# Four gated layers on eight cores: the state-space input block of layer three merged into its attention block

### Which function is being tuned?

```python
h = _layernorm(x, ln_g, ln_b)                    # state-space branch
x, z = jnp.split(h @ Win, 2, axis=-1)
x = silu(sum(xp[:, k:k + L, :] * Wconv[:, k] for k in range(4)) + bconv)
dbc = x @ Wx
dt = softplus(dbc[..., :4] @ Wdt + bdt)
dA, dBx = exp(dt * -exp(Alog)), dt * B * x
h_t = dA_t * h_{t-1} + dBx_t ; y_t = sum_n h_t * C_t      # 16 states, forward and backward
s = gelu(concat((y + Dp * x) * silu(z) @ Wout) + x)
for i in range(6):                               # gate network
    x = attn_layer(shift_tokens(x), Wqkv[i], q_scale[i], k_scale[i], Wo[i]) + x
    x = ffn_layer(shift_tokens(x), ln_g[i], ln_b[i], W1[i], b1[i], W2[i], b2[i]) + x
```

### What does the change do?

`mamba_input_stage` is gone as a block. Its operations stand as `m_...` operations in the slots of `l2_ffn_stage`, in slots -6 to 3, on the same engines; slots run from -8. There are no new tiles for its data but small ones: it uses buffers that this block needs only later (weight slot 1 of wqkv, wo and w1, the scan's own dA, rows, dBx, hs) and PSUM banks 4, 5 and 6. Waits guard this: weights of block 1 are loaded only behind dt*x and the start of ysum, the first `scores`, `turn` and `pv` wait for the last state-space reader of their bank. SP loads the state-space parameters first, then the constants, then with no wait the first weights; the gates and the B and C rows are stored behind `move_values(0)`, and the first `spread_rows` behind these stores. kT is cleared in its first 32 columns only. The TensorE, VectorE, ScalarE and POOL slots have a new cyclic order, and the scans, their decays and sums run one tile later.

```diff
-def mamba_input_stage(g, mb):
...
+        m_zs = part(spare_w, 0, [P, 2, SEQ])
+        m_xc = part(spare_w, 2 * SEQ, [P, 2, SEQ])
+        m_soft = part(spare_w, 4 * SEQ, [P, 2, SEQ])
+        m_hn = part(spare_w, 4 * SEQ, [P, NT, D])
+        m_hT = part(spare_o, 0, [P, SEQ])
+        m_win = part(spare_o, SEQ, [P, 2, P])
+        m_win1 = part(w1[:, 1], 0, [P, 2, P])
...
+        m_xp = part(mb.dA[:].rearrange("p a b -> p (a b)"), 0, [P, 2, SEQ + 2 * PAD])
...
         def all_tiles(slot):
-            for m in range(-3, M + 4):
+            for m in range(-8, M + 4):
                 slot(m)
...
+                    sp.dma_start(dst, src).then_inc(m_loaded, 16)
+            sp.dma_start(m_ln[:], g.w["L2_attn_ln"]).then_inc(m_loaded, 16)
+            sp.dma_start(band_f[:], g.c["band"]).then_inc(const_loaded, 16)
             sp.dma_start(rope[:], g.c["rope"]).then_inc(const_loaded, 16)
...
+            sp.wait_ge(pad_ready, 1)
+            move_values(0)
+            sp.wait_ge(m_zs_ready, 2)
+            sp.dma_start(mb.gates, m_zs).then_inc(m_stored, 16)
+            for u in range(2):
+                sp.wait_ge(m_low_ready, u + 1)
+                sp.dma_start(mb.bc[u].rearrange("c n t -> (c n) t"), m_low[2 * STATES:4 * STATES, u]).then_inc(m_stored, 16)
+            sp.wait_ge(m_stored, 48)
             for s in range(mb.ROWS):
                 mb.spread_rows(sp, s)
             for m in range(M):
                 d, t = m // TILES, m % TILES
-                move_values(m)
+                if m:
+                    move_values(m)
                 for c in range(2):
                     s = scan_of(m - 1, c)
                     if s is not None and s + mb.ROWS < SCANS:
                         mb.spread_rows(sp, s + mb.ROWS)
                 if t == 1 and d + 1 < DEPTH:
+                    if d == 0:
+                        sp.wait_ge(m_dtx_ready, 2)
+                        sp.wait_ge(m_sum_started, 2)
...
             def slot(m):
+                scale(m - 3, 2)
+                unit_length(m - 2, 1)
+                add_bias(m - 4)
+                scale(m - 3, 3)
+                scan_sum(m - 3, 0)
+                scan_sum(m - 3, 1)
+                scale(m - 2, 0)
+                m_sum(m - 3, 1)
+                m_sum(m - 2, 0)
                 scaled_rotary(m - 2)
+                m_deviation(m + 2)
                 unit_length(m - 1, 0)
                 inverse_deviation(m - 3)
                 scale(m - 2, 1)
-                add_bias(m - 3)
-                scale(m - 2, 2)
-                unit_length(m - 1, 1)
-                scale(m - 2, 3)
-                scan_sum(m - 1, 0)
-                scan_sum(m - 1, 1)
-                scale(m - 1, 0)
 
...
+            def m_project(m, u):
+                if m:
+                    return
+                pe.wait_ge(m_loaded, M_LOADED)
+                pe.wait_ge(m_hT_ready, 1)
+                if u:
+                    pe.wait_ge(m_xp_ready, 1)
+                nc.tensor.matmul(g.ps[:, 5], (m_win, m_win1)[u][:, 0], m_hT, start=True, stop=True).then_inc(m_in_ready, 1)
+                if u:
+                    pe.wait_ge(m_zs_ready, 1)
+                nc.tensor.matmul(g.ps[:, 6], (m_win, m_win1)[u][:, 1], m_hT, start=True, stop=True).then_inc(m_in_ready, 1)
+
+            def m_low_rank(m, u):
+                if m:
+                    return
+                pe.wait_ge(m_xc_ready, u + 1)
+                pe.wait_ge(m_xp_ready, 2)
+                if u:
+                    pe.wait_ge(m_zs_ready, 2)
+                nc.tensor.matmul(g.ps[0:DT_RANK, m_bank(u)], m_wx[:, u, 0:DT_RANK], m_xc[:, u], start=True, stop=True)
+                nc.tensor.matmul(g.ps[2 * STATES:4 * STATES, m_bank(u)], m_wx[:, u, DT_RANK:], m_xc[:, u],
+                                 start=True, stop=True).then_inc(m_low_product, 1)
+
+            def m_steps(m, u):
+                if m == 0:
+                    pe.wait_ge(m_dt4_ready, u + 1)
+                    pe.wait_ge(m_low_ready, u + 1)
+                    nc.tensor.matmul(g.ps[:, m_bank(u)], m_wdt[:, u], m_dt4[:, u], start=True, stop=True).then_inc(m_dt_product, 1)
 
             def turn_y(m):
...
             def slot(m):
-                project(m - 2, 0)
-                pv(m - 4, 2)
-                scores(m - 3, 1)
-                pv(m - 4, 3)
-                project(m - 2, 1)
-                mix(m - 4)
-                scores(m - 3, 2)
-                shift(m - 4)
-                turn(m - 3, 0)
-                project(m - 2, 2)
-                turn_xn2(m - 4)
-                pv(m - 3, 0)
-                gates(m - 4)
-                scores(m - 3, 3)
-                turn(m - 3, 1)
-                turn_qk(m - 2, 0)
-                halves(m - 4)
-                pv(m - 3, 1)
-                turn(m - 3, 2)
-                turn_qk(m - 2, 1)
-                feed(m - 4)
-                turn_y(m - 1)
-                turn(m - 3, 3)
-                scores(m - 2, 0)
+                mix(m - 3)
+                scores(m - 2, 2)
+                m_low_rank(m - 1, 0)
+                shift(m - 3)
+                turn(m - 2, 0)
+                project(m - 1, 2)
+                m_low_rank(m - 1, 1)
+                turn_xn2(m - 3)
+                pv(m - 2, 0)
+                gates(m - 3)
+                scores(m - 2, 3)
+                m_steps(m - 1, 0)
+                turn(m - 2, 1)
+                turn_qk(m - 1, 0)
+                m_project(m, 0)
+                halves(m - 3)
+                m_turn(m + 2)
+                turn(m - 2, 2)
+                feed(m - 3)
+                turn_qk(m - 1, 1)
+                pv(m - 2, 1)
+                turn_y(m)
+                m_steps(m - 1, 1)
+                turn(m - 2, 3)
+                scores(m - 1, 0)
+                m_project(m, 1)
+                project(m, 0)
+                pv(m - 2, 2)
+                scores(m - 1, 1)
+                pv(m - 2, 3)
+                project(m, 1)
...
+            def m_step_sizes(m, u):
+                if m:
+                    return
+                dve.wait_ge(m_in_ready, 4)
+                dve.wait_ge(m_dt_product, u + 1)
+                dve.wait_ge(m_soft_ready, u + 1)
+                nc.vector.tensor_scalar(m_floor[:, u], g.ps[:, m_bank(u)], mb.vec[:, u, 1:2], 0.0,
+                                        ALU.add, ALU.max).then_inc(m_dt_ready, 1)
+                dve.wait_ge(m_dt_ready, u + 1)
+                mch.done(nc.vector.tensor_tensor(mb.dt[:, u], m_floor[:, u], m_soft[:, u], ALU.add))
+                mch.join()
+                nc.vector.tensor_tensor(mb.dtx[:, u], mb.dt[:, u], m_xc[:, u], ALU.mult).then_inc(m_dtx_ready, 1)
 
             def norms(m, k):
...
             def slot(m):
+                m_convolve(m, 0)
+                m_moments_of(m + 6)
+                cosines(m - 1, 1)
+                inverse_sums(m - 2, 2)
+                sines(m - 1, 1)
+                rotate(m - 1, 1)
+                maxima(m - 2, 3)
+                bands(m)
+                copy_probs(m - 2, 1)
+                pads(m + 1)
+                m_convolve(m, 1)
+                gate_hidden(m - 3)
+                scan_in(m - 2, 0)
+                inverse_sums(m - 2, 3)
+                m_low_copy(m - 1, 1)
+                feed_out(m - 3)
+                copy_probs(m - 2, 2)
+                scan(m - 2, 0)
+                m_step_sizes(m - 1, 0)
+                m_negate(m - 1)
+                scan_out(m - 2, 0)
+                scan_in(m - 2, 1)
+                maxima(m - 1, 0)
+                scan(m - 2, 1)
+                scan_out(m - 2, 1)
+                m_step_sizes(m - 1, 1)
+                copy_probs(m - 2, 3)
+                inverse_sums(m - 1, 0)
+                cosines(m, 0)
+                maxima(m - 1, 1)
+                sines(m, 0)
                 norms(m, 0)
                 rotate(m, 0)
                 mix_out(m - 2)
                 norms(m, 1)
                 moments_of(m - 2)
+                m_low_copy(m, 0)
                 maxima(m - 1, 2)
                 copy_probs(m - 1, 0)
                 normalize_shifted(m - 2)
+                m_normalize(m + 5)
                 inverse_sums(m - 1, 1)
-                cosines(m, 1)
-                inverse_sums(m - 1, 2)
-                sines(m, 1)
-                rotate(m, 1)
-                maxima(m - 1, 3)
-                copy_probs(m - 1, 1)
-                gate_hidden(m - 2)
-                scan_in(m, 0)
-                scan_in(m, 1)
-                inverse_sums(m - 1, 3)
-                copy_probs(m - 1, 2)
-                feed_out(m - 2)
-                scan(m, 0)
-                scan(m, 1)
-                scan_out(m, 0)
-                maxima(m, 0)
-                scan_out(m, 1)
-                copy_probs(m - 1, 3)
-                inverse_sums(m, 0)
-                cosines(m + 1, 0)
-                maxima(m, 1)
-                sines(m + 1, 0)
 
             def scan_in(m, c):
```

(43 more changed lines are left out.)

357 lines of the change are left out of this document (177 added, 180 removed).

### Where does the old version spend its time?

The page is one execution under the profiler, slowest core; times in us unless marked ns, Lnnn a source line. Parts: engine busy times, 40 slices in busy tenths (PEclk is TensorE's granted clock), DMA queues, the critical chain, the costliest instruction groups (busy, mean ns, idle before and its releaser), DMA issues. The chain is left out here.

```text
span 1172.3 us, 22787 instructions; the slowest of 8 cores (1159.5 to 1172.3 us)
## 1 busy us (share of the span) xinstructions
PE 958.5 (82%) x8091; PEld 671.5 (57%) x8091; DVE 749.1 (64%) x1566; ACT 697.1 (59%) x1939; POOL 360.0 (31%) x345
## 2 busy tenths in 40 slices
PE   3789998389997416799999999999999998635997
PEld 2356676245665103576767667666766667523776
DVE  3644553224564336888898988989898896223453
ACT  1456655137775223687777778777877876412674
POOL 1612231102333103454354454444444443110000
PEclk9999998688999566999999999999999998756998
DMA  4200000310000135452333353341452211024000
GB/s 115 103 1 2 1 1 2 93 61 1 1 2 1 32 82 136 102 136 71 84 104 103 82 123 75 74 142 46 101 143 65 63 52 29 1 63 148 1 2 5
DMA packets 36631, 71.76 MB, mean 61 GB/s; under 512 B 11152, under 2 KB 16552, under 8 KB 36520
## 3 DMA queue, kind: packets, MB, share of 16 engines
q1 hardware_dynamic: 36520, 70.31, 22.9%
HBM read 51.16 MB, written 1.05 MB: 45 GB/s over the span
## 5 line engine op out<-in xcount | busy, mean ns | idle before, releaser
L2359 ACT ACTIVATE l2f_p<-ps,l2f_negmax 128x96 f32<-128x96 f32 x384 | 125.9, 341 | 67.1 <-DVE l2f_negmax L2182 66.9
L1967 PE MATMUL ps<-l2f_wqkv,l2f_xsT 128*128 128x512 f32 x288 | 143.8, 623 | 11.3 <-DMA l2f_wqkv<-L_ffn_Wqkv_dram 9.9
L64 ACT ACT_TABLE_LOAD x110 | 141.1, 1283 | 4.4 <-PEq L37 2.5
L274 POOL TENSOR_TENSOR l_p<-l_p,l_rinv 128x256 f32<-128x256 f32 (+18 forms) x64 | 74.8, 1168 | 211.6 <-DVE l_rinv L268 211.6
L1860 POOL TENSOR_TENSOR l2f_cosd<-l2f_cosd,l2f_rn 128x1024 f32<-128x1024 f32 x48 | 91.6, 1909 | 151.0 <-DVE l2f_cosd L2175 151.0
L261 ACT ACTIVATE l_p<-ps,l_negmax 128x128 f32<-128x128 f32 (+27 forms) x160 | 79.5, 502 | 55.6 <-DVE l_negmax L245 54.5
L1902 POOL TENSOR_TENSOR l2f_p<-l2f_p,l2f_rinv 128x384 f32<-128x384 f32 x96 | 80.7, 840 | 68.1 <-DVE l2f_rinv L2190 68.1
L2000 PE MATMUL ps<-l2f_kT,l2f_qT 64*64 64x96 f32 x1536 | 85.6, 251 | 0.0
L1967 PEld LDWEIGHTS ps<-l2f_wqkv,l2f_xsT 128*128 128x128 f32 x288 | 50.4, 195 | 53.8 <-issue 37.2
L2000 PEld LDWEIGHTS ps<-l2f_kT,l2f_qT 64*64 64x64 f32 x1536 | 67.3, 134 | 23.3 <-issue 23.3
L2154 DVE TENSOR_TENSOR l2f_cosd<-ps,l2f_rot 128x1024 f32<-128x1024 f32 x48 | 58.0, 1207 | 33.9 <-ACT l2f_sq L2313 33.9
(11 more groups left out here) (260 smaller groups left out, 2150.8 us busy)
## 6 DMA issues: line engine op xcount, KB each, us to landing
mamba_rows<-mamba_low_rank SPq DMA_DIRECT2D x64, 256.0 KB, 5.8
l2f_wqkv<-L_ffn_Wqkv_dram SPq DMA_DIRECT2D x18, 512.0 KB, 7.7
l2f_vw<-l2f_vt SPq DMA_DIRECT2D x24, 384.0 KB, 4.9
l_w<-L_w_dram SPq DMA_DIRECT2D x10, 768.0 KB, 11.3
l2f_vw<-l2f_vt SPq DMA_DIRECT2D x24, 256.0 KB, 3.8
l2f_wo<-L_ffn_Wo_dram SPq DMA_DIRECT2D x6, 512.0 KB
l2f_vw<-l2f_vt SPq DMA_DIRECT2D x18, 128.0 KB, 2.3
l2f_w<-L_ffn_W_dram SPq DMA_DIRECT2D x6, 344.0 KB
```

The lines of the kernel that those rows point to most:

```text
L64: self.nc.scalar.preload_act_table_set(name)
L274: self.nc.gpsimd.tensor_tensor(self.p[:, n % self.bufs, :, 0:nk], self.p[:, n % self.bufs, :, 0:nk], self.rinv[:, n].unsqueeze(2).broadcas ...
L1967: ins = nc.tensor.matmul(g.ps[:, 2 * (k % 2) + hf], xsT[:, WINDOW + t * P:WINDOW + (t + 1) * P], wqkv[:, d % SLOTS, k * HD + hf * 512:k * ...
L2359: ins = nc.scalar.activation(p[:, i % 2, c], g.ps[:, 4, c * KW:(c + 1) * KW], ACT.Exp, bias=negmax[:, s, col:col + 1], accum_out=rowsum[:, ...
```

### What were the times without the change?

| | us |
|---|---|
| median of 3 runs (1174.66 to 1178.08) | 1174.79 |
| the profiled execution | 1174.14 |
| its span, slowest core (cores 1159.5 to 1172.3) | 1172.3 |
| busy: PE, DVE, ACT, POOL | 958.5, 749.1, 697.1, 360.0 |
| mean granted clock of TensorE, slowest core | 0.914 |

### Did it help?

Run time went down by 2.5%.

The changed kernel takes 1146.84 us (median of 4 runs, 1144.61 to 1147.74) against 1174.72 before on the same chip: ratio 0.9754, 95% interval 0.9731 to 0.9778, 27.9 us less. Forecast were 1145.8 and a range of 1134 to 1157. The profiled execution took 1146.27 us; its slowest core, core 4, has a span of 1144.5. The experiments ran on four chips, each beside the kernel before, so kernels are compared by their ratios to it; 0.001 of ratio is 1.2 us.

The account below looks back on a forecast made before the run. Input block, head and filling (81 us) were taken as chains of steps and waits, the full pipeline as bound by work and its order. -34.3, -0.4, +0.8, +4.1, +0.8 sum to -29.0; 1174.8 becomes 1145.8 us, range 1134 to 1157.

Parts of the forecast that it names:

- A: Layer's start to first q projection: two chains, queued loads up to the weights and the gate, meet there; minus 34.3 us.
- E: Emptying: tile 23's scan comes between the last tile's copies; the last copy slips 1.3, pv(3) 0.8; plus 0.8 us.
- C: Round after tile 1's first cosines: it holds two scans where it held one; plus 0.8 us.
- B: First projection to tile 1's first cosines: low-rank, dt and softplus steps added, two scans removed; 27.0 us, minus 0.4.
- my own bounds, 23.5 and 31.6: B's length in us with TensorE at full clock all through, 23.5, and at half clock, 31.6.
- filling stays at half clock: B is plus 4.2, with 1 us of queueing in A 1151.4 us; or weights land later, 1150.1; chance 0.10.
- D: Full pipeline, 23 rounds: plus 0.38 in 15 one-scan, minus 0.2 in 8 two-scan rounds; together plus 4.1 us.
- rival 2: New order pays: turn_y's wait for feed_out goes, D is minus 7, not plus 4.1; 1134.7 us; chance 0.22.
- rival 3: Second scan collides with POOL's sum: two-scan rounds cost 0.46 each, D is 9.4, time 1151.1 us; chance 0.12.
- Rival 5: k copy slips by all put ahead of turn_qk(1), 1.7 us a round; slower, 1180.7 us; chance 0.03.
- The covers that I named: In B, SP's B and C stores and 8 broadcasts, needed some 12 us later, cost nothing, or up to 2 us.
- My sign of a wrong B: A wait over 3 us on TensorE after the first projection would show a queue's order holding an engine.

Follow-up runs that it names:

- the two runs with the chains: Changed kernel with exp(Alog) moved to just ahead of the first softplus, 1148.96 us (0.9786); then also scale vectors and q, k weights issued ahead of constants, 1145.3 (0.9753).
- the added products: Changed kernel plus unread TensorE products sized to waits, three and three in the filling, six in the emptying, last scan behind last copy; 1139.03 us, ratio 0.9708.
- the run with eleven products: Changed kernel plus unread TensorE products in the filling: five behind the last low-rank product, six ahead of tile 0's k turn; 1143.8 us, ratio 0.9741.
- The run with feed last: Changed kernel with the old order around turn_qk(1): pv(1) ahead, feed behind it, copy_probs(2) ahead of feed_out; 1148.16 us, ratio 0.9768.
- the run with the sums late: Changed kernel with GpSimd's scale of quad 0 put ahead of the two scan sums; 1147.5 us, ratio 0.9767.
- the run with the last scan moved: Changed kernel with tile 23's scan and output part put behind VectorE's last copy of probabilities; 1145.4 us, ratio 0.9754.
- D's gains of 1.1, 1.8 and 4.4 us: Three runs: sums late; feed last; and both on the changed kernel with rotary tables moved into GpSimd's idle time, the last 1144.5 us, ratio 0.9749.
- the kernel with everything: Changed kernel with added products at both ends, last scan moved, feed last, sums late and rotary tables in GpSimd's idle time; 1133.59 us, ratio 0.9661.

### Why was the prediction right or wrong?

The total was right, 1.0 us off, and in part by luck: stages A to E together gave -26.6, against -29.0 summed, and 1.1 came from outside these stages, where nothing was changed. In C and E the mean hides two opposite misses each.

**A, -34.3 forecast, -32.5 measured.** The mechanism held: the first projection lies 18.6 us after the first load on core 4 (19.1 forecast), behind two chains that meet, as the two runs with the chains show. What was off is the base: I took 53.4 from core 1, and the mean of the eight cores before is 51.5. A stage's saving should be taken against all cores.

**B, -0.4 forecast, +1.0 measured.** The step that failed is "I take 27.0, the nearest to the row", and with it "the full clock in at least half of it": a granted clock of 0.72 on core 4 means half clock for 16 of the 28.7 us. By my own bounds, 23.5 and 31.6, that share gives 28.0 as an estimate; measured are 28.4. The rows before spoke for it: this stretch had 0.66, and the full clock at 444 to 448 did not last: core 1 has half of it again from 452 to 464. The 0.81 at 404 to 408 was a clock that fell, with all of it at 404 to 406 and less behind, not one on its way up. The rival "filling stays at half clock" was true in part. The forecast's lower bound, 23.5 at the full clock, is 25.1 with the added products. TensorE's idleness ahead of the fall was in my own working (it waits for ScalarE after 415); the price of the products behind it was not followed.

**C, +0.8 forecast, +0.4 measured, by two terms of opposite sign.** The mean of 39.7 is of two levels: 38.8 to 38.9 in four cores, with 3.4 us at half clock, and 40.6 to 40.7 in the other four, with 6.8 (the last two windows of core 4 in the result). Four cores of the run with eleven products and core 2 of the one with products at both ends, in the same order, kept the full clock in C and took 38.5; before, seven of eight cores kept it and took 39.3. So the stage itself became 0.8 shorter, though it holds two scans for one, and the clock took back 1.3. "Plus 0.8" for the second scan failed; why it costs nothing there I did not trace.

**D, +3.9 for 21 rounds forecast, +4.1 measured, by other terms.** One-scan rounds: 0.38 forecast, 0.25 measured. The k copy did slip by 0.36 against the hidden values; 0.11 comes back later in the round, where I did not trace. The run with feed last shows that the order around `feed` makes all of it, and that the wait at `turn_y` (0.38 in it as before the change, none in the changed kernel) is worth nothing there; so rival 2 falls. Two-scan rounds: -0.2 forecast, -0.07 measured; that is -0.57 from the order and +0.50 from scan and sum, by the run with the sums late. The order's part holds that the sum no longer meets the second output part (0.83 before): the collision moved to the scan. So rival 3 was real in its mechanism (the second scan 1.82 instead of 1.21); of the 0.85 us that it could give back I had taken 0.2 and it took 0.50, but the order gave 0.57 and not 0.4. By the rule of the Trainium skill, SBUF — State Buffer, section Who interferes with whom, that a VectorE instruction with two SBUF inputs contends with a GpSimd one that reads SBUF, the trace agrees: the scan starts 0.73 before the sum's end and is 0.61 longer. The third term I had not seen: three odd rounds, 1.0 us together, from the rotary tables that GpSimd now makes beside `rotate`.

**E, +1.0 forecast with D's last two rounds, +0.4 measured.** The late copy does hold the last `pv` (1.13 us), worth 0.65 by the run with the last scan moved. Larger is what I took as given: whether TensorE keeps its clock sets 17.9 or 20.75. Where the half clock lasted equally long in the two rounds (6.8 and 17 us), they took 41.7 to 41.9 us before (five cores) and 43.7 after (three): the stage itself is +1.9, of which 0.7 lie in the round before the last, and the mean is +0.4 because the clock was at half for 16.1 us in the mean after and for 20.7 before. Products in the waits, with the scan moved, take 4.2 us off the two rounds.

**Rival 5** (the k copy late by 1.7) fell: it slips 0.36. That `pv(1)` makes room is my reading and was not tested. The covers that I named held: in all eight cores the input parts and decays of the first two scans start without a wait. My sign of a wrong B, a wait over 3 us on TensorE, did come in two cores: 3.55 us on core 1 and 3.25 on core 7, ahead of the k turn, for GpSimd's unit length. But their B, 27.9 and 28.0, is below the mean of 28.4, so here it marks no loss.

What stays open: D's gains of 1.1, 1.8 and 4.4 us changed the ratio by +0.0013, +0.0014 and -0.0005, which is +1.5, +1.6 and -0.6 us, when on top of the products the last of them gave 5.5. Two such ratios together leave 3 to 4 us undecided, so the time can't speak on the smaller two. The emptying, 0.4 to 1.5 longer in these three, goes with the clock: it was at half for 19.6, 25.0 and 20.9 us of it in the mean of the cores, against 16.1 in the changed kernel and none in the kernel with everything, where E is 34.2. Whether the shorter round makes the clock fall earlier or chance does, one profile each does not tell.

### What carries over to other kernels?

When two blocks are joined, look at TensorE's waits in the joined part, not only at the sum of chains: behind a wait of 2 to 3 us the products cost double here. Where such a wait can't be removed, products that nobody reads, sized about as long as it, were worth 5 to 8 us here, a moved scan included; too many of them cost as much as the clock gives. Compare stages over all cores by the same marks, and cores with the same granted clock with each other: a mean of two levels of the clock can look like a forecast come true. One core's stage, and the total of a few runs, can each hide 2 us. And an order change is read in the length of a round, with every engine's rare work (tables, loads) looked up in it.
